# Where the source one-hots of the last four chunks of a graph scatter are made, and by which engines

**Profile.** The page is one execution under the profiler, slowest core; times in us unless marked ns, Lnnn a source line. Parts: engine busy times, 40 slices in busy tenths (PEclk is TensorE's granted clock), DMA queues, the critical chain, the costliest instruction groups (busy, mean ns, idle before and its releaser), DMA issues.

```text
span 480.4 us, 7059 instructions
## 1 busy us (share of the span) xinstructions
PE 453.1 (94%) x2281; PEld 283.5 (59%) x2281; DVE 308.3 (64%) x646; ACT 190.8 (40%) x379; POOL 140.5 (29%) x155
## 2 busy tenths in 40 slices
PE   5999999999778999999999999999999999999995
PEld 2533366665556999544444788756754887444442
DVE  7789989899859776479413635858896400564015
ACT  3489566665438772312310236424431331011010
POOL 4089234433462008100000644645420350000000
PEclk9999999999898999999999999999999999999999
DMA  7800000000018004356320000001103100000002
GB/s 263 303 0 0 1 3 1 2 2 1 2 43 310 1 2 144 119 195 238 90 69 0 1 0 1 1 0 22 66 1 110 66 1 0 1 0 0 0 1 87
DMA packets 13602, 25.82 MB, mean 54 GB/s; under 512 B 896, under 2 KB 1280, under 8 KB 13568
## 3 DMA queue, kind: packets, MB, share of 16 engines
q1 hardware_dynamic: 13568, 25.38, 15.4%
HBM read 24.33 MB, written 1.05 MB: 53 GB/s over the span
## 4 chain that ended last, share of the span: by engine, by line
PE 72%; DVE 19%; issue 4%; ACT 3%; DVEq 2%; DMA 0%; POOL 0%; POOLq 0%; SPq 0%; ACTq 0%
PE ring L1289 24%; PE banks L1468 6%; PE ring L1295 5%; DVE HH L944 3%; PE ring L1591 3%; PE banks L1529 3%; PE banks L1607 3%; PE ring L1607 3%; PE ring L1690 3%; PE banks L1517 2%; DVE W_SD L970 2%; PE ring L1327 2%; DVE X L926 2%; PE banks L1564 2%; PE banks L1408 2%
## 5 line engine op out<-in xcount | busy, mean ns | idle before, releaser
L1289 PE MATMUL ring<-G,WA 128*128 128x512 f32 x160 | 70.2, 593 | 1.2 <-DVE HH L1116 0.9
L1289 PEld LDWEIGHTS ring<-G,WA 128*128 128x128 f32 x160 | 29.8, 190 | 36.1 <-issue 35.6
L477 POOL TENSOR_TENSOR A_SD<-A_SD,HH 128x128 f32 x64 | 32.3, 505 | 56.6 <-ACT HH L654 48.5
L1408 PE MATMUL banks<-RB,WB 128*128 128x128 f32 x256 | 44.6, 299 | 0.0
L608 ACT ACTIVATE sd<-mv,eps 128x1 f32<-128x1 f32 x32 | 9.4, 294 | 84.9 <-DVE mv L1090 84.9
L513 POOL TENSOR_TENSOR RB<-X,vec 128x512 f32<-128x512 f32 x8 | 10.0, 1269 | 100.0 <-DVE X L1112 73.1
L1116 DVE TENSOR_TENSOR HH<-ring,RB 128x512 f32<-128x512 f32 x10 | 6.9, 692 | 48.0 <-PE ring L1289 42.9
L594 ACT ACTIVATE WA<-ring 128x512 f32<-128x512 f32 x42 | 24.1, 590 | 30.8 <-PE ring L1295 30.8
L1408 PEld LDWEIGHTS banks<-RB,WB 128*128 128x128 f32 x256 | 36.2, 202 | 0.0
L1234 DVE TENSOR_REDUCE G<-ring 128x256 f32<-128x2048 f32 x8 | 18.3, 2292 | 24.1 <-PE ring L1591 24.1
L944 DVE TENSOR_REDUCE HH<-banks 128x6 f32<-128x768 f32 x32 | 28.4, 951 | 1.7 <-PE banks L1371 1.5
(11 more groups left out here) (210 smaller groups left out, 945.1 us busy)
## 6 DMA issues: line engine op xcount, KB each, us to landing
WA<-in_wqkv SPq DMA_DIRECT2D x2, 1024.0 KB, 8.1
WB<-in_wo SPq DMA_DIRECT2D x2, 1024.0 KB, 8.0
WC<-in_w SPq DMA_DIRECT2D x2, 1024.0 KB, 7.8
G<-in_w SPq DMA_DIRECT2D x1, 2048.0 KB, 12.9
G<-in_w SPq DMA_DIRECT2D x2, 1024.0 KB, 6.8
WA<-in_xT SPq DMA_DIRECT2D x4, 256.0 KB, 4.0
WA<-in_wqkv SPq DMA_DIRECT2D x4, 256.0 KB, 4.4
vec<-in_g SPq DMA_DIRECT2D x4, 256.0 KB, 7.8
```

Of the source, the lines that this page charges most:

```text
L477: pool.tensor_tensor(win, win, cnt_g[:, q, :, :], ALU.add).then_inc(group_added, 1)
L1289: last = nc.tensor.matmul(t[:, :], lhs(k), rhs_(k), start=(k == 0), stop=(k == n_k - 1))
L1408: last = nc.tensor.matmul(weights, src_wide[:, slot_, q, :, j], weight_hot[:, slot_, q, :, j], start=False, stop=(j == 1), skip_group_chec ...
```

**Old kernel.**

| what | value |
|---|---|
| time, median of 3 runs | 483.29 us (480.75 to 487.25) |
| the profiled execution's own time | 482.19 us |
| its span in the trace | 480.4 us |
| TensorE busy | 453.1 us (94%) |
| VectorE busy | 308.3 us (64%) |
| ScalarE busy | 190.8 us (40%) |
| GpSimd busy | 140.5 us (29%) |
| first counts of the loop on ScalarE | 61.46 us |

**Reference program.**

```python
bias = jnp.full((n, n), NEG, dtype=x.dtype)
bias = bias.at[diag, diag].set(0.0)
bias = bias.at[dst, src].set(edge_weight.astype(x.dtype))
...
sums = jax.ops.segment_sum(beta[dst], src, num_segments=x.shape[0])
...
scores = jnp.einsum('hnd,hmd->hnm', q, k) / np.sqrt(HEAD_DIM)
scores = scores + bias[None, :, :]
```

**Change tried.** Chunks 12 to 15 now take the way of chunks 2 to 11: GpSimd writes the distances, ScalarE squares and rectifies them in place. Chunks 12 and 13 are put in the buffers that the loop used for them already, chunks 14 and 15 in the place of K's weights, once K's last block is computed. ScalarE makes chunks 12 and 13 before the loop and takes K's last block after chunk 11; it makes chunks 14 and 15 inside the loop, one pass behind each of chunks 8 to 11. VectorE makes none of the four. The branch for wide groups waits for all early one-hots.

```diff
--- before.py
+++ after.py
@@ -28,7 +28,9 @@
 ROWS = CODE + 3
 BIT = 16.0
 PAIRS = NG // 2
-EARLY = 3 * NI // 4
+EARLY = NI
+BEFORE = NI - 2
+RECTIFIED_AT = {8: (14, 0), 9: (14, 1), 10: (15, 0), 11: (15, 1)}
 AHEAD = 3
 NEG = -1000000000.0
 EPS = 1e-05
@@ -265,8 +267,11 @@
         dst_hot = slots(xf[:, 1024:2048].bitcast(BF16))
         weight_hot = slots(RB[:, :, :].rearrange("p b n -> p (b n)"))
         def src_hot_of(c):
-            return early_hot[c // 8][:, c % 8, :, :, :] if c < EARLY else src_hot[:, c % 2, :, :, :]
-
+            if c < 12:
+                return early_hot[c // 8][:, c % 8, :, :, :]
+            return src_hot[:, c % 2, :, :, :] if c < BEFORE else last_hot[:, c % 2, :, :, :]
+
+        last_hot = slots(WA[:, 1, :, :].rearrange("p k n -> p (k n)")[:, 0:1024].bitcast(BF16))
         src_wide = slots(WB[:, :, :].rearrange("p b n -> p (b n)"))
 
         cnt_g = hf[:, 256:768].rearrange("p (q b n) -> p q b n", q=GI, b=NB)
@@ -477,17 +482,23 @@
                 pool.tensor_tensor(win, win, cnt_g[:, q, :, :], ALU.add).then_inc(group_added, 1)
 
             pool.wait_ge(early_ready, 2)
-            for c in range(2, EARLY):
+            def distances(c):
                 pool.tensor_tensor(src_hot_of(c),
                                    iota_2[:, :, :].rearrange("p (q n) j -> p q n j", q=1).broadcast_to([P, GI, P, 2]),
                                    lo_key[:, c * CH:(c + 1) * CH].rearrange("p (q n j) -> p q n j", n=1, j=2).broadcast_to(
                                        [P, GI, P, 2]), ALU.subtract).then_inc(key_distance, 1)
+
+            for c in range(2, BEFORE):
+                distances(c)
             pool.memset(A_SD[:, :, :], 0.0).then_inc(zeroed, 1)
             link(pool.memset(W_SD[:, :, :], NEG))
             for b in range(NB):
                 pool.affine_select(out=W_SD[:, b, :], in_=W_SD[:, b, :], compare_op=ALU.not_equal, fill=0.0,
                                    base=b * P, pattern=[[-1, N]], channel_multiplier=1).then_inc(diag_set, 1)
             pool.iota(window_i[:, :], pattern=[[WIN, NWIN]], base=0, channel_multiplier=0).then_inc(zeroed, 1)
+            wait_full(pool, ("KT", NB - 1))
+            for c in range(BEFORE, EARLY):
+                distances(c)
             pool.wait_ge(base_ready, 1)
             pool.wait_ge(zeroed, 2)
             pool.engine_nop().then_inc(group_added, GI)
@@ -618,18 +629,23 @@
                 act.activation(rows_r[:, r * 1024:(r + 1) * 1024], turned_codes[1], ACT.Copy).then_inc(rows_r_ready, 1)
             for b in range(NB):
                 evac(("QT", b), QB[:, b, :], bias=q0s[:, 0, b:b + 1], scale=SCALE)
-            def early_hots(c):
-
-                act.wait_ge(key_distance, c - 1)
-                act.activation(src_hot_of(c), src_hot_of(c), ACT.Square).then_inc(distance_squared, 1)
-                act.wait_ge(distance_squared, c - 1)
-                act.activation(src_hot_of(c), src_hot_of(c), ACT.Relu, bias=1.0, scale=-1.0).then_inc(early_ready, 1)
-
-            for c in range(2, EARLY):
-                early_hots(c)
-                if c % 3 == 1:
+            def early_part(c, part):
+
+                if part == 0:
+                    act.wait_ge(key_distance, c - 1)
+                    act.activation(src_hot_of(c), src_hot_of(c), ACT.Square).then_inc(distance_squared, 1)
+                else:
+                    act.wait_ge(distance_squared, c - 1)
+                    act.activation(src_hot_of(c), src_hot_of(c), ACT.Relu, bias=1.0,
+                                   scale=-1.0).then_inc(early_ready, 1)
+
+            for c in range(2, BEFORE):
+                for part in range(2):
+                    early_part(c, part)
+                if c % 3 == 1 and c < 11:
                     evac(("KT", c // 3 - 1), KB[:, c // 3 - 1, :], bias=col[:, 1, c // 3 - 1:c // 3])
-            evac(("KT", NB - 1), KB[:, NB - 1, :], bias=col[:, 1, NB - 1:NB])
+                if c == BEFORE - 3:
+                    evac(("KT", NB - 1), KB[:, NB - 1, :], bias=col[:, 1, NB - 1:NB])
 
             def widen(slot_, hot_, ready, lap):
 
@@ -668,6 +684,8 @@
                         if 1 <= q <= 2 and c + AHEAD < NI:
                             take_beside(beside_scatter()[c + AHEAD][q - 1])
                     take_value(c)
+                    if c in RECTIFIED_AT:
+                        early_part(*RECTIFIED_AT[c])
             with act.Else():
                 for c in range(-AHEAD, NI):
                     for name in beside_scatter()[c + AHEAD] if c + AHEAD < NI else ():
@@ -995,12 +1013,11 @@
                             base = window_start(word, (q + 1) % GI)
                         if more:
                             dst_part(c + 2, q)
-                        if more and q == GI - 1 and c + 2 >= EARLY:
-                            src_hots(c % 2, chunk(lo_key, c + 2))
                         fold(g + q, q, win)
                         if more:
                             weight_part(c + 2, q)
             with dve.Else():
+                dve.wait_ge(early_ready, BEFORE)
                 dve.tensor_copy(dst_rel, dstT).then_inc(rebuild_step, 1)
                 with dve.Fori(0, NWIN) as w:
                     dve.wait_ge(rebuild_step, w * 6 + 1)
```

**Forecast.** VectorE was taken to pace the scatter loop, with ScalarE having little slack just ahead of it. The terms -3.2 + 0.4 + 3.8 = +1.0 us gave 484.3 us, within 479.8 to 487.5 us.

**After the run.** The edit cost 0.69% of the run time.

The changed kernel takes 485.63 us (median of 42 runs, 483.44 to 488.03) against 482.24 us for the kernel before in the runs beside it. The ratio is 1.0069, 95% interval 1.0058 to 1.0081: slower by 0.7%, or 3.4 us, which is clear of the noise but within 2%. The profiled execution after has a span of 484.4 us, 4.0 us more than before; its own time, 486.41 us, is 0.8 us above the median of its kernel, so the traces show a somewhat larger loss than the medians.

A forecast was written before the change was run, and what follows sets the result against it.

The forecast's parts named there:

- The direction: Whole kernel: slower, +1.0 us; chances 0.01 faster by over 2%, 0.97 within 2%, 0.02 slower by over 2%.
- all three terms of the sum: Loop gain -3.2 us, ScalarE's passes inside the loop +0.4 us, late start ahead of the loop +3.8 us.
- The start: Ahead of the loop: ScalarE's four passes behind K's last block delay the first counts by 4 x 1.05 - 0.40 = 3.8 us.
- The missing term: Ahead of the loop: TensorE's third pair of score tiles starts late, waiting for banks ScalarE empties; no size given.
- The gain: In the scatter loop: four VectorE one-hots removed, 2.7 us, plus 0.5 us of ScalarE's widening wait; about 3.2 us back.
- ScalarE inside the loop: Four passes behind four chunks, each fitting 1.22 us of idle time; 0.4 us charged for the chunk that also empties V.
- The way to the other side: First chunks: VectorE catches up, the widening's whole wait goes, half the late start is hidden; 480.5 us, no separate chance.
- off the path: Ahead of the loop: GpSimd's two passes behind K's last block end near 60 us, before its first count; no cost.

**Why the prediction came out at the right side and too small.**

I forecast 484.3 us, 1.0 us above the 483.29 us of the kernel before, and the kernel took 485.63 us, 3.4 us above the 482.24 us of the kernel before in the runs beside it. That the two absolute times are only 1.3 us apart is luck of the base, which stood 1.05 us above the later median. The direction came out for the reason given, a late start that outweighs what the loop gives back. The size did not: all three terms of the sum were too large, a fourth was absent, and the errors in part cancelled.

The main cause of the slowdown is the late start of the scatter loop (16 chunks of edges, of which chunk 0 is the first): by chunk 1 it is 5.47 us late, and the four source one-hots taken off VectorE give back only 1.90 us of that in chunks 10 to 13. With one line of the change altered, so that ScalarE takes K's last block behind its passes for chunks 12 and 13 and not ahead of them, the kernel took 482.65 us instead of 485.63 us. With the late start alone put into the kernel before, and all else left as it was, it took 488.30 us, 1.23% more than the kernel before.

The start. The prediction said that ScalarE's four passes for chunks 12 and 13 stand behind K's last block instead of in its 4.45 us of idle time, and move the first counts, ScalarE's first copy in the loop, by 3.8 us. They moved the widening of chunk 0, ScalarE's f32 copy of its source one-hots, by 3.82 us. With four matmuls that nobody reads put into TensorE's idle time, so that it kept its full clock, VectorE's first step of the loop (its first clear) was 3.39 us late. So this term was 0.4 us too large: the first score tile followed the widening by 0.95 us instead of 1.15 us, and the first counts waited 0.18 us for TensorE instead of 0.40 us.

The missing term. The prediction saw that TensorE's third pair of score tiles would start late, and priced it at nothing. TensorE was idle for 3.46 us, the granted clock was 0.50 (1.2 of 2.4 GHz) from 62 to 67 us, and a group's f32 matmuls took 1.17 us instead of 0.69 us. The four filler matmuls in the gap, ScalarE as late as ever, brought the clock to 1.00 and the start of chunk 1 forward by 2.07 us. Section "Part 1: The HAM clock gate" of the page "TensorE: Matmul & The Clock Gate" of the Trainium skill says that the array's clock is gated to half when TensorE has been idle; these runs agree, with 0.50 in place of 1.00. This is the largest error of the sum.

The gain. The prediction took the four one-hots at their median of 0.686 us, 2.7 us, and added 0.5 us for the part of ScalarE's wait on them that would fall away. Leaving them out of the kernel before, with nothing put in their place, shortened chunks 10 to 13 by 1.93 us. The rest lies in VectorE's own work around them: its dst one-hots took 0.4 us more, it idled 0.4 us more, and part of each one-hot had overlapped the operation behind it. ScalarE's wait on the one-hots, 1.73 us in one case, gave nothing: it had been slack. The term was 1.3 us too large.

ScalarE inside the loop. The prediction charged 0.4 us for its four passes there. Chunks 10 to 13 take 20.14 us with them and 20.11 us without them, less than traces differ by: they fit into idle time of some 1.2 us at the end of a chunk. The term was 0.4 us too large.

The way to the other side. The prediction named a VectorE that catches up in the first chunks, and gave 480.5 us for it without a sum. Nothing was caught up: the loop is 5.47 us late at chunk 1 and 5.48 us at chunk 10.

GpSimd. Its two late passes were called off the path, and in the change they are: the late start alone, without them, made the first clear as late (66.67 and 66.68 us). But they cost VectorE 1.5 us (an operation of 0.25 us became 1.76 us), which became visible as soon as ScalarE was on time. With K's last block taken behind ScalarE's passes, the first clear was 1.55 us late, TensorE was idle for 1.89 us, its clock was 0.66 in the mean from 62 to 67 us, and chunk 1 began 2.84 us late, 1.55 us by the late weight one-hots and 1.29 us in chunk 0. That the idle 1.89 us brought the clock down is argued, as no run filled them. So this kernel took 482.65 us and gained nothing. With only chunks 12 and 13 moved, ahead of K's last block and without GpSimd's late passes, the operation took 0.25 us again and the kernel 480.88 us, ratio 0.9967, whose interval (0.9928 to 1.0006) still holds 1.

The sum by the traces: 3.39 us start, 2.07 us clock and -1.90 us loop make 3.56 us, and the last clear is 3.57 us late. The 0.4 us from there to the end of the span is a balance of three. By its third row maximum behind the loop the change is 4.11 us late, 0.54 us more: VectorE's first row maximum took 1.77 us instead of 0.89 us, beside an addition of GpSimd. Another 0.27 us go where the granted clock is 0.50 for longer than before (149.7 to 156.5 us against 148.2 to 151.6 us): sixteen f32 matmuls of TensorE in this stretch took 3.42 us instead of 3.16 us. And 0.36 us come back between 364 and 368 us; the cause of that is open. That makes the 4.0 us between the two profiled spans.

**What to carry to other kernels.**

Where an engine's program order puts a wait for another engine ahead of work that doesn't need it, the work doesn't fill the wait: look for the idle time ahead of the evacuation, and put the new work in front of it. When a change makes TensorE wait at the start of a stage, price a half clock behind the wait too; here it was 2.07 us on top of 3.4 us. And what a removed instruction is worth in a paced loop is best read from the period with and without it, not from its own duration: 0.48 us of 0.69 us here.

**What the runs showed of the hardware that I had not expected.**

TensorE's clock fell after a gap of 1.89 us as well as in one of 3.46 us. In the longer one it went to 0.50 at 60.9 us, 2.1 us into the gap; with the shorter one it went to 0.50 at 63.6 us, 1.4 us after TensorE had begun to work again. It stayed at 1.00 when four matmuls whose result nobody reads filled the longer gap. And it falls without such a gap: in the kernel before it is 0.50 from 127.7 to 131.1 us, inside the loop, where TensorE had not been idle for more than 1.30 us at a time since the loop began. That cost nothing visible, as VectorE paces there: chunk 13, into which it falls, took 5.49 us, the two chunks ahead of it 5.56 and 5.52 us.

A VectorE operation on 128x64 elements with both inputs in SBUF took 1.76 us beside a pass of GpSimd with two SBUF inputs, and 0.25 us without one, while the two of VectorE's reductions out of PSUM that ran beside the same passes took 0.95 us each, as before. Section "Who interferes with whom" of the page "SBUF — State Buffer" of the Trainium skill says that a VectorE instruction with two SBUF inputs contends with a GpSimd instruction that reads SBUF, since its second input comes through a read interface that the two share, and that this contention is an exclusive lock. The trace agrees: the operation started at 58.16 us, behind GpSimd's second pass (57.93 us), and ended at 59.92 us, GpSimd's pass at 59.83 us.

In these traces, which of the two engines took longer went with which had started first. Behind the loop VectorE's first row maximum took 1.77 us in the four traces in which it started 0.03 to 0.04 us after GpSimd's last addition, and 0.86 to 0.89 us in the four in which it started during the addition before; there GpSimd's last addition took 1.71 to 1.73 us instead of 1.26 us.
